# Layer 0's depthwise 3x3: two taps on TensorE, four on VectorE, three scaled on ScalarE and added up on GpSimd

## Chip, core and metric

One core of a Trainium2 chip. The metric is the device time of one execution of the whole program in microseconds. The program has four layers; the change touches layer 0 alone.

## What is computed

Layer 0 takes `x` (16 images, 96 channels, 56 by 56 pixels) to 576 hidden channels, runs a depthwise 3x3 over them, and comes back to 96:

```python
logits = _conv1x1(x, w_mask) + b_mask
mask = (logits >= 0)
mask_dilate = _maxpool3x3(mask)
pooled = jnp.mean(x, axis=(2, 3))
vector = ...                                   # per image, the upper half of 576 channel scores
h = relu(bn1(_conv1x1(x, w_pw1))) * mask_dilate * vector
h = relu(bnd(_dwconv3x3(h, w_dw))) * mask * vector
h = bn2(_conv1x1(h, w_pw2)) * mask
return x + h
```

The other layers (a state-space scan, two Fourier mixers with float8 feed-forwards) follow in phases of their own, with a barrier between phases.

## The kernel before

`layer0_phase` works image by image (`b`, 16 of them). The 576 hidden channels are five tiles `t` of 128, 128, 128, 128 and 64 partitions (`HT`), the 3136 pixels are `NCH` = 7 chunks of 8 rows (448 columns). A step `u` is one chunk of one tile, 35 per image. The 3x3 goes by units of two chunks (16 rows, 896 columns); the seventh chunk is a unit by itself, so a tile has three pair units and a single one, an image 20 units (`G`).

What happens to a step: PE makes the up product of the chunk into `psU`, two buffers (`up_product`); ACT applies scale, bias and Relu into the ring `up` of five (`up_norm`, L493); POOL multiplies by the dilated mask into the padded `grid` (L535). For a unit, PE then adds the first three taps into `psD` by products with diagonal matrices `diag` (L451), one chunk after the other; DVE adds the other six taps to `psD` with one `scalar_tensor_tensor` each (L646, `wdw` holds the weights); ACT empties `psD` into `h2` with scale, bias and Relu (L514). `psD` has room for two units, so PE's taps of a unit wait until ACT has emptied the unit two before.

The way back to 96 channels is done while the next image is in its tile 0: for each chunk PE sums the five tiles of `h2` into `psO`, one buffer (`down`, L427), ACT copies it with scale and bias (`down` of ACT, L484), DVE multiplies by the mask and adds `x` (L630, L632). In tiles 2 and 3 PE also makes the mask logits of the next image (L421), one chunk behind each unit from the tenth, and DVE thresholds them (`mask_chunk`, L609); after tile 3 DVE dilates that mask in four instructions (L617 to L623) and copies the next image's gates (L603).

Every engine runs its own list in the order in which it is written; semaphores alone couple them. A count is kept for each: `dw_tap` counts DVE's tap instructions, `grid_ready` POOL's chunks, `h2_ready` the emptied units. All loops over images are written as: first image, seven turns of two, last image. On PE and ACT the up product and the up step of a chunk stand four steps ahead of the taps (`BEHIND` = 4).

Of the kernel before, what the change touches and what calls it, by code (L numbers as in the profile page):

```python
# [15 lines left out]
C = 96  # L16
# [23 lines left out]
def after(q):  # L40

    return q + 1 + AHEAD

def room(q, depth):

    return q + 1 + AHEAD - depth
# [240 lines left out]
HT = [(0, 128), (128, 128), (256, 128), (384, 128), (512, 64)]  # L288
NT = len(HT)
UP = 5  # L290
TAPS_PE = 3

def layer0_phase(nc, B, x_dram, w, x1_dram):

    with Phase(nc, "l0") as p:
        x = [p.sb(f"x{s}", [C, L]) for s in range(2)]
        pooled = p.sb("pooled", [C, B])
        wsal = p.sb("wsal", [C, HID])
# [103 lines left out]
        def _(pe):  # L403
# [32 lines left out]
            def image(b, s, i, first=False, last=False):  # L436
                for u in range(Q + BEHIND):
                    if u < Q and (first or u >= BEHIND):
                        up_product(b, s, u)
                    if u >= Q and not last:  # L440
                        up_product(b + 1, 1 - s, u - Q)
                    if 0 <= u - DOWN_AT < NCH and not first:
                        down(b - 1, 1 - s, u - DOWN_AT)
                    if u >= BEHIND:
                        t, c = divmod(u - BEHIND, NCH)
                        q = b * Q + u - BEHIND
                        pe.wait_ge(grid_ready, after(q + (c < NCH - 1)))
                        pe.wait_ge(h2_ready, room(b * G + t * GT + c // 2, 2))
                        for k in range(TAPS_PE):
                            r0 = 8 * c + k // 3  # L450
                            mm = pe.matmul(psD[:, c % 4, :, 0:W], diag[:, t, k], grid[:, (t + s * NT) % 2, r0:r0 + 8, k % 3:k % 3 + W],  # L451
                                           start=k == 0, stop=k == TAPS_PE - 1)
                        mm.then_inc(dw_psum, 1)
# [11 lines left out]

        @block.scalar
        def _(act):
            for sem in (up_ready, h2_ready, o_affine):
                act.sem_inc(sem, AHEAD)
            act.wait_ge(pooled_done, after(B - 1))  # L470
            act.activation(pooled[:], pooled[:], ACT.Copy, scale=1.0 / L).then_inc(acs, 1)
            act.wait_ge(pes, 1)
            act.activation(score[:].rearrange("p (k n) -> p k n", k=2), psD[0:B].rearrange("p s a b -> p s (a b)")[:, 0:2, 0:HID // 2], ACT.Sigmoid).then_inc(acs, 1)
            act.wait_ge(const, 16 * NC0)
            act.activation(tmp[:, :, 0:1], par[:, :, 3:4], ACT.Sqrt, bias=eps_col[:]).then_inc(acs, 1)
            act.activation(tmp[:, :, 2:3], par[:, :, 7:8], ACT.Sqrt, bias=eps_col[:]).then_inc(acs, 1)
            act.activation(tmp2[:, 0:1], par2[:, 3:4], ACT.Sqrt, bias=eps_col[0:C]).then_inc(acs, 1)
            act.wait_ge(dv, ALL_DONE)

            def down(b, s, c):  # L480
                if c == 0:
                    act.wait_ge(stored, 16 * b + 16)
                act.wait_ge(o_psum, after(b * NCH + c))
                act.activation(out[:, c * CH:(c + 1) * CH], psO[0:C, 0:CH], ACT.Identity, scale=aff2[:, 0:1], bias=aff2[:, 1:2]).then_inc(o_affine, 1)  # L484

            def up_norm(b, s, u):
                t, c = divmod(u, NCH)
                n = HT[t][1]
                if u == 0:
                    act.wait_ge(cur_ready, after(b))  # L490
                act.wait_ge(up_psum, after(b * Q + u))
                act.wait_ge(grid_ready, room(b * Q + u, UP))
                act.activation(up[0:n, u % UP].rearrange("p r w -> p (r w)"), psU[0:n, (u + s) % 2, 0:CH], ACT.Relu,  # L493
                               scale=cur[s][0:n, 0, t:t + 1], bias=cur[s][0:n, 1, t:t + 1]).then_inc(up_ready, 1)

            def image(b, s, i, first=False, last=False):
                for u in range(Q + NORM2):
                    if u < Q and (first or u >= BEHIND):
                        up_norm(b, s, u)
                    if Q <= u < Q + BEHIND and not last:  # L500
                        up_norm(b + 1, 1 - s, u - Q)
                    if 0 <= u - DOWN_AT < NCH and not first:
                        down(b - 1, 1 - s, u - DOWN_AT)

                    if u >= NORM2:
                        t, c = divmod(u - NORM2, NCH)
                        n = HT[t][1]
                        if c % 2 == 0 and c < NCH - 1:
                            continue
                        lo, nc_ = c - c % 2, 1 + c % 2  # L510
                        act.wait_ge(dw_tap, (b * G + t * GT + c // 2 + 1) * TAPS_DVE + AHEAD)
                        if t == 0:
                            act.wait_ge(o_psum, after((b - 1) * NCH + c))
                        act.activation(h2[0:n, t, lo * CH:(c + 1) * CH].rearrange("p (r w) -> p r w", w=W),  # L514
                                       psD[0:n, lo % 4:lo % 4 + nc_, :, 0:W].rearrange("p s r w -> p (s r) w"), ACT.Relu,
                                       scale=cur[s][0:n, 2, t:t + 1], bias=cur[s][0:n, 3, t:t + 1]).then_inc(h2_ready, 1)
            images_of_three(act, B, image)
            for c in range(NCH):
                down(B - 1, 1, c)

        @block.gpsimd
        def _(pool):
            pool.sem_inc(grid_ready, AHEAD)
            pool.wait_ge(dv, ALL_DONE)

            def image(b, s, i):
                pool.wait_ge(dil_ready, after(4 * b + 3))
                for t in range(NT):
                    n = HT[t][1]

                    pool.wait_ge(dw_tap, (b * G + t * GT - GT) * TAPS_DVE + AHEAD)
                    for c in range(NCH):
                        u = t * NCH + c
                        pool.wait_ge(up_ready, after(b * Q + u))
                        pool.tensor_tensor(grid[0:n, (t + s * NT) % 2, 1 + 8 * c:9 + 8 * c, 1:W + 1], up[0:n, u % UP],  # L535
                                           dil[0:n, s, 8 * c:8 * c + 8], ALU.mult).then_inc(grid_ready, 1)
            with pool.Fori(0, B // 2) as i:
                for s in range(2):
                    image(2 * i + s, s, i)

        @block.vector
        def _(v):
# [91 lines left out]
            def image(b, s, i, first=False, last=False):  # L634
                for t in range(NT):
                    for lo in range(0, NCH, 2):
# [2 lines left out]
                        q = b * G + t * GT + lo // 2  # L639
                        v.wait_ge(dw_psum, after(b * Q + t * NCH + chunks[-1]))  # L640
                        a = psD[:, lo % 4:lo % 4 + nc_, :, 0:W].rearrange("p s r w -> p (s r) w")
                        for n, k in enumerate(range(TAPS_PE, 9)):
                            if n:
                                v.wait_ge(dw_tap, after(q * TAPS_DVE + n - 1))
# [1953 lines left out]
```

## Time and profile before

| | |
|---|---|
| median of 3 runs | 27301.1 us (27282.5 to 27319.03) |
| the profiled execution: time, span | 27321.28 us, 27319.5 us |
| the stage of this change (loop over the images) | about 199 us to 3133 us of the span |
| busy over the whole span: PE, DVE, ACT, POOL | 77%, 82%, 47%, 56% |

The profile is one execution. Engines: PE is TensorE, DVE is VectorE, ACT is ScalarE, POOL is GpSimd. "Idle before" in a row is the time in which the engine had nothing running ahead of it, with the instruction that released it. A float32 matmul of 448 columns leaves two records, so the three taps of one chunk are "x6". L numbers are lines of the kernel before.

### The profile page before, as it was taken

To read this page: it belongs to the slowest core of one execution; us is meant where nothing else is said; L and a number is where in the kernel's file an instruction comes from. 1 tells how busy PE (TensorE), PEld (TensorE's weight loads), DVE (VectorE), ACT (ScalarE), POOL (GpSimd) and SP (SyncE) were. 2 spreads that over 40 slices of the span, in tenths; PEclk is the share of its full clock that TensorE was granted. 3 is DMA by queue.
4 is the path that set the end of the run, shared out by engine and by line. 5 is a ranking of instruction groups with operands and counts; after the bars stand their busy time and mean duration, and the time that the engine had idled before them with its cause. 6 is when DMAs were issued, how large, how long until landed. Compare 5 with 4: busy or idle time off the path is not lost. (4 is left out here: it accounts for less than half of the span.)

```text
span 27319.5 us, 288429 instructions
## 1 busy us (share of the span) xinstructions
PE 21075.0 (77%) x72027; PEld 10581.8 (39%) x72027; DVE 22328.0 (82%) x22077; ACT 12969.2 (47%) x16503; POOL 15249.4 (56%) x8804
## 2 busy tenths in 40 slices
PE   6888899776777777777777777777777368978888
PEld 2333344222333333333333333333333123575575
DVE  7778620888999999999999999999999763475676
ACT  1222331986444444444444444444444245555556
POOL 1222100002999999999999999999999420002003
PEclk9999999888999999999999999999999789987988
DMA  1000264777888888888888888888888893345435
GB/s 40 15 11 15 66 130 96 229 238 221 199 196 199 197 200 199 196 200 197 199 199 195 200 197 199 199 195 199 198 198 200 221 242 85 99 94 82 113 80 87
DMA packets 1999824, 4320.32 MB, mean 158 GB/s; under 512 B 654263, under 2 KB 927447, under 8 KB 1945722
## 3 DMA queue, kind: packets, MB, share of 16 engines
q1 hardware_dynamic: 1962586, 4162.02, 67.2%
q10 hardware_dynamic: 36096, 147.74, 1.6%
q14 instruction: 994, 8.14, 0.1%
q8 instruction: 148, 2.42, 0.0%
HBM read 3507.55 MB, written 801.75 MB: 158 GB/s over the span
## 5 line engine op out<-in xcount | busy, mean ns | idle before, releaser
L1515 POOL TENSOR_TENSOR scan_c_then_hc<-scan_h,scan_c_then_hc 128x784 f32<-128x784 f32 x6144 | 11210.8, 1848 | 623.5 <-DVE scan_h L1484 617.8
L1372 PE MATMUL scan_psY<-scan_c_then_hc,scan_ident 128*128 128x512 f32 (+1 forms) x24576 | 8950.2, 496 | 5.4 <-ACT scan_y L1429 4.7
L1419 ACT ACTIVATE scan_da<-scan_dt,scan_at 128x784 f32<-128x784 f32 x4608 | 4345.9, 943 | 3982.0 <-DVE scan_h L1484 3982.0
L1484 DVE TENSOR_TENSOR_SCAN scan_h<-scan_da,scan_h,scan_psB 128x784 f32<-128x784 f32 x3456 | 6231.3, 1830 | 0.0
L1359 PE MATMUL scan_psB<-scan_brow,scan_sel 96*128 96x512 bf16 (+1 forms) x12288 | 2876.6, 337 | 3816.5 <-DVE scan_h L1484 3742.7
L1372 PEld LDWEIGHTS scan_psY<-scan_c_then_hc,scan_ident 128*128 128x128 f32 x24576 | 4376.6, 192 | 3682.2 <-issue 3020.4
L1507 POOL TENSOR_TENSOR scan_b_then_db<-scan_u,scan_b_then_db 128x784 f32<-128x784 f32 x1536 | 2847.8, 1854 | 3903.1 <-ACT scan_b_then_db L1407 3748.5
L1465 DVE TENSOR_TENSOR scan_psB<-scan_u,scan_psB 128x784 f32<-128x784 f32 x4608 | 4281.2, 958 | 273.1 <-PE scan_psB L1359 216.2
L1359 PEld LDWEIGHTS scan_psB<-scan_brow,scan_sel 96*128 96x128 bf16 x12288 | 840.3, 98 | 5843.6 <-DVE scan_h L1484 5522.7
L646 DVE SCALAR_TENSOR_TENSOR l_psD<-l_grid,l_wdw,l_psD 128x896 f32<-128x896 f32 (+1 forms) x1920 | 1985.0, 1039 | 582.6 <-PE l_psD L451 525.6
L2370 POOL TENSOR_TENSOR output_tiny<-output_bq 128x1 f32<-128x1 f32 x224 | 95.0, 424 | 4216.7 <-DVE output_h L2422 4216.7
L1407 ACT ACTIVATE scan_b_then_db<-scan_psB 128x784 f32<-128x784 f32 x1536 | 1264.6, 823 | 2481.1 <-PE scan_psB L1359 2481.1
L1484 DVE TENSOR_TENSOR_SCAN scan_h<-scan_psB,scan_h,scan_b_then_db 128x784 f32<-128x784 f32 x1152 | 2097.9, 1821 | 0.0
L1484 DVE TENSOR_TENSOR_SCAN scan_h<-scan_da,scan_psB 128x784 f32<-128x784 f32 x1152 | 2008.1, 1770 | 0.0
L535 POOL TENSOR_TENSOR l_grid<-l_up,l_dil 128x448 f32<-128x448 f32 (+1 forms) x560 | 626.7, 1125 | 2445.1 <-ACT l_up L493 2238.7
L1419 ACT ACTIVATE scan_psB<-scan_dt,scan_at 128x784 f32<-128x784 f32 x1536 | 1409.8, 918 | 1131.3 <-DVE scan_h L1484 1131.3
L451 PE MATMUL l_psD<-l_grid,l_diag 128*128 128x448 f32 x3360 | 1510.9, 588 | 229.1 <-ACT l_h L514 224.8
L1053 PE MATMUL dt_psT<-dt_raw,dt_wdt 128*128 128x448 f32 x1344 | 757.4, 714 | 463.1 <-ACT dt_raw L1073 463.0
L451 PEld LDWEIGHTS l_psD<-l_grid,l_diag 128*128 128x128 f32 x3360 | 657.8, 204 | 1040.8 <-issue 767.3
L873 PE MATMUL conv_ps<-conv_x,conv_band 112*112 112x424 f32 (+3 forms) x2688 | 982.6, 528 | 31.6 <-DMA conv_band<-dw_pad 31.6
L514 ACT ACTIVATE l_h<-l_psD,l_cur 128x896 f32<-128x896 f32 (+1 forms) x320 | 320.8, 1002 | 1287.7 <-DVE l_psD L646 1286.5
L855 DVE MEMSET conv_pad<- 1x1 f32 x96 | 5.7, 59 | 944.6 <-ACT conv_o L888 943.5
(247 smaller groups left out, 25945.6 us busy)
## 6 DMA issues: line engine op xcount, KB each, us to landing
scan_c_then_hc<-bc_rows SPq DMA_DIRECT2D x3072, 784.0 KB, 9.0
scan_dt<-dt SPq DMA_DIRECT2D x384, 392.0 KB
scan_u<-u SPq DMA_DIRECT2D x384, 392.0 KB
dt<-dt_dt SPq DMA_DIRECT2D x96, 896.0 KB, 4.0
u<-dt_u SPq DMA_DIRECT2D x96, 896.0 KB, 5.9
spectrum_y<-first_step SPq DMA_DIRECT2D x64, 1218.0 KB
y<-scan_y ACTq DMA_DIRECT2D x192, 392.0 KB, 8.3
scan_brow<-b_rows SPq DMA_DIRECT2D x384, 147.0 KB
```

The costliest lines, as they stand in the source:

```text
L451: mm = pe.matmul(psD[:, c % 4, :, 0:W], diag[:, t, k], grid[:, (t + s * NT) % 2, r0:r0 + 8, k % 3:k % 3 + W], start=k == 0, stop=k == TAPS ...
L646: v.scalar_tensor_tensor(a, grid[:, (t + s * NT) % 2, r0:r0 + 8 * nc_, k % 3:k % 3 + W], wdw[:, t, k:k + 1], a, ALU.mult, ALU.add).then_in ...
L873: mm = pe.matmul(out[:, :, lo:lo + n_], band[s][:, k], x[s][:, bs, lo + d:lo + d + n_], start=j == 0, stop=j == KSZ - 1)
L1053: mm = pe.matmul(psT[:, m % 2, t, 0:CH], wdt[:, m // NCH, t], raw[:, r, half], start=True, stop=True)
L1359: mm = pe.matmul(psB[:, out, lo:hi], sel[d][:, n, :], brow[d][:, t0 + lo:t0 + hi], start=True, stop=True)
L1372: mm = pe.matmul(psY[:, lo:hi], ident[:], hc[:, i % CR, lo:hi], start=n == 0 and d == 0, stop=n == NS - 1)
L1407: act.activation(bsb[:], psB[:, slot(d * G + g, SECOND), 0:SC], ACT.Copy).then_inc(bsb_ready, 1)
L1419: act.activation(out, dt[d][:, t0:t0 + SC], ACT.Exp, bias=0.0, scale=at[d][:, n:n + 1]).then_inc(da_ready, 1)
L1465: dve.tensor_tensor(db, u[d][:, t0:t0 + SC], db, ALU.mult).then_inc(db_ready, 1)
L1484: dve.tensor_tensor_scan(h[:, n, way], decay[:, way], db[:, way], 0.0 if c == 0 else h[:, n, last:last + 1], ALU.mult, ALU.add).then_inc(h ...
L1507: pool.tensor_tensor(bsb[:], u[d][:, t0:t0 + SC], bsb[:], ALU.mult).then_inc(dbsb_ready, 1)
L1515: pool.tensor_tensor(c, h[:, n], c, ALU.mult).then_inc(hc_ready, 1)
```

## The change

Of the nine taps, PE keeps two (k = 0, 1) and DVE four (k = 2 to 5). ACT makes the other three (k = 6 to 8) with a Copy whose scale is the weight: the first into `tap_sum`, two buffers that alternate by unit, the other two into `taps`, one buffer each. POOL adds the two `taps` into `tap_sum`, and DVE adds `tap_sum` to `psD` as the last step of a unit. `dw_tap` now counts five steps per unit (`STEPS`). In ACT's step the instruction that empties PSUM (`norm2`) stands before the taps (`scaled_taps`). POOL's list is now written four steps ahead for the mask product, followed by the unit's adds. PE does both up products of a pair before the pair's taps. To make room, five small tensors of the prologue (`wsal`, `bsal`, `score`, `left`, `gate`) now lie inside `h2`, and `diag` holds 10 matrices in place of 15.

```diff
-TAPS_PE = 3
+TAPS_PE = 2
+TAPS_ACT = 3
...
+        tap_sum = p.sb("tap_sum", [128, 2, 16, W])
+        taps = p.sb("taps", [128, TAPS_ACT - 1, 16, W])
...
+        TAPS_DVE = 9 - TAPS_PE - TAPS_ACT
+        STEPS = TAPS_DVE + 1
-        NORM2 = BEHIND + 1
+        NORM2 = 2
...
+        def unit_ending(u):
+            t, c = divmod(u, NCH)
+            if c % 2 == 0 and c < NCH - 1:
+                return None
+            return t, c - c % 2, 1 + c % 2, t * GT + c // 2
...
+                        if c % 2 or c == NCH - 1:
+                            pe.wait_ge(grid_ready, after(b * Q + u - BEHIND + (c < NCH - 1)))
+                            pe.wait_ge(h2_ready, room(b * G + t * GT + c // 2, 2))
+                            for cc in range(c - c % 2, c + 1):
+                                for k in range(TAPS_PE):
...
+            def scaled_taps(b, s, unit):
+                t, lo, nc_, g = unit
+                q = b * G + g
+                act.wait_ge(grid_ready, after(b * Q + t * NCH + min(lo + nc_, NCH - 1)))
+                for n in range(TAPS_ACT):
+                    k = 9 - TAPS_ACT + n
+                    if n == 0:
+                        act.wait_ge(dw_tap, (q - 1) * STEPS + AHEAD)
+                    else:
+                        act.wait_ge(tap_added, (q - 1) * (TAPS_ACT - 1) + n + AHEAD)
+                    r0 = 8 * lo + k // 3
+                    dst = taps[:, n - 1, 0:8 * nc_] if n else tap_sum[:, g % 2, 0:8 * nc_]
+                    act.activation(dst, grid[:, (t + s * NT) % 2, r0:r0 + 8 * nc_, k % 3:k % 3 + W], ACT.Copy,
+                                   scale=wdw[:, t, k:k + 1]).then_inc(tap_ready, 1)
...
             def image(b, s, i, first=False, last=False):
...
+                for u in range(Q + NORM2 * last):
+                    if u + BEHIND < Q:
+                        up_norm(b, s, u + BEHIND)
+                    elif not last:
+                        up_norm(b + 1, 1 - s, u + BEHIND - Q)
+                    if u >= NORM2 and unit_ending(u - NORM2):
+                        norm2(b, s, unit_ending(u - NORM2))
+                    if u < NORM2 and not first and unit_ending(u - NORM2 + Q):
+                        norm2(b - 1, 1 - s, unit_ending(u - NORM2 + Q))
+                    if u + 1 < Q and unit_ending(u + 1):
+                        scaled_taps(b, s, unit_ending(u + 1))
+                    if u < NCH and not first:
+                        down(b - 1, 1 - s, u)
...
+            def add_taps(b, unit):
+                t, lo, nc_, g = unit
+                q = b * G + g
+                for n in range(1, TAPS_ACT):
+                    pool.wait_ge(tap_ready, q * TAPS_ACT + n + 1 + AHEAD)
+                    if n > 1:
+                        pool.wait_ge(tap_added, q * (TAPS_ACT - 1) + n - 1 + AHEAD)
+                    acc = tap_sum[:, g % 2, 0:8 * nc_]
+                    pool.tensor_tensor(acc, acc, taps[:, n - 1, 0:8 * nc_], ALU.add).then_inc(tap_added, 1)
+
+            def image(b, s, i, first=False, last=False):
...
+                for u in range(Q):
+                    if u + BEHIND < Q:
+                        masked(b, s, u + BEHIND)
+                    elif not last:
+                        masked(b + 1, 1 - s, u + BEHIND - Q)
+                    if unit_ending(u):
+                        add_taps(b, unit_ending(u))
...
-                        for n, k in enumerate(range(TAPS_PE, 9)):
+                        for n, k in enumerate(range(TAPS_PE, TAPS_PE + TAPS_DVE)):
...
+                        v.wait_ge(tap_added, (q + 1) * (TAPS_ACT - 1) + AHEAD)
+                        v.wait_ge(dw_tap, after(q * STEPS + TAPS_DVE - 1))
+                        v.tensor_tensor(a, tap_sum[:, (t * GT + lo // 2) % 2, 0:8 * nc_], a, ALU.add).then_inc(dw_tap, 1)
```

ACT's list in tile 1 of the first image, before: L493 is the up step, L514 empties a unit.

```order
L493 ACTIVATE l_up<-l_psU,l_cur 128x448 x2
L514 ACTIVATE l_h<-l_psD,l_cur 128x896
L493 ACTIVATE l_up<-l_psU,l_cur 128x448 x2
L514 ACTIVATE l_h<-l_psD,l_cur 128x896
L493 ACTIVATE l_up<-l_psU,l_cur 128x448
L514 ACTIVATE l_h<-l_psD,l_cur 128x448
```

The same place on ACT in the change: L507 is the up step, L531 empties a unit, L522 are the three scaled taps.

```order
L507 ACTIVATE l_up<-l_psU,l_cur 128x448
L522 ACTIVATE l_tap_sum<-l_grid,l_wdw 128x896
L522 ACTIVATE l_taps<-l_grid,l_wdw 128x896 x2
L507 ACTIVATE l_up<-l_psU,l_cur 128x448
L531 ACTIVATE l_h<-l_psD,l_cur 128x896
L507 ACTIVATE l_up<-l_psU,l_cur 128x448
L522 ACTIVATE l_tap_sum<-l_grid,l_wdw 128x896
L522 ACTIVATE l_taps<-l_grid,l_wdw 128x896 x2
L507 ACTIVATE l_up<-l_psU,l_cur 128x448
L531 ACTIVATE l_h<-l_psD,l_cur 128x896
L522 ACTIVATE l_tap_sum<-l_grid,l_wdw 128x448
L522 ACTIVATE l_taps<-l_grid,l_wdw 128x448 x2
```

Three taps now stand between the up steps, and the up step that feeds POOL's second chunk of a pair comes behind the three taps of that pair's unit.

POOL's list for a tile, before: the seven mask products of a tile and nothing else.

```order
L535 TENSOR_TENSOR l_grid<-l_up,l_dil 128x8x56
L534 REGISTER_ALU
L535 TENSOR_TENSOR l_grid<-l_up,l_dil 128x8x56
L534 REGISTER_ALU
L535 TENSOR_TENSOR l_grid<-l_up,l_dil 128x8x56
```

POOL's list for a tile in the change: L570 is the mask product, L581 an add of a scaled tap.

```order
L570 TENSOR_TENSOR l_grid<-l_up,l_dil 128x8x56 x2
L581 TENSOR_TENSOR l_tap_sum<-l_tap_sum,l_taps 128x896 x2
L570 TENSOR_TENSOR l_grid<-l_up,l_dil 128x8x56 x2
L581 TENSOR_TENSOR l_tap_sum<-l_tap_sum,l_taps 128x896 x2
L570 TENSOR_TENSOR l_grid<-l_up,l_dil 128x8x56 x2
L581 TENSOR_TENSOR l_tap_sum<-l_tap_sum,l_taps 128x896 x2
L570 TENSOR_TENSOR l_grid<-l_up,l_dil 128x8x56
L581 TENSOR_TENSOR l_tap_sum<-l_tap_sum,l_taps 128x448 x2
```

The adds of a unit stand behind the mask product of the chunk four steps ahead.

## Rows read from the trace of the kernel before

**Rows 1.** Windows, 500 to 2500 us: busy of PE, PEld, DVE, ACT, POOL; clock, DMA.

```profile
500.00:2500.00 2000.00, 1733.83 (x3991) 746.37 (x3991) 1587.91 (x1612) 527.26 (x679) 431.27 (x383) 0.91 0.05 14
```

**Rows 2.** One line's instructions, L603: durations, first and last start.

```profile
L603 DVE COPY l_cur<-l_affg x16: 171/994/997, 179.3 to 2895.8; 128x20 f32 x14, 128x20 f32<-128x20 f32 x2
```

**Rows 3.** DVE timeline, one image: start, length (us), line; idle before.

```profile
1253.74 0.99 DVE L603 COPY l_cur<-l_affg 128x20 f32 x1
...
1270.79 11.33 DVE L646 SCALAR_TENSOR_TENSOR l_psD<-l_grid,l_wdw,l_psD 128x896 f32<-128x896 f32 x12 [2.02 <-PE l_psD L451]
1292.51 7.12 DVE L646 SCALAR_TENSOR_TENSOR l_psD<-l_grid,l_wdw,l_psD 128x896 f32<-128x896 f32 x6 [10.38 <-PE l_psD L451]
...
1306.77 7.11 DVE L646 SCALAR_TENSOR_TENSOR l_psD<-l_grid,l_wdw,l_psD 128x896 f32<-128x896 f32 x6 [4.78 <-PE l_psD L451]
...
1334.65 0.62 DVE L630 TENSOR_TENSOR l_out<-l_out,l_mask 96x448 f32<-96x448 f32 x1
...
1335.85 25.35 DVE L646 SCALAR_TENSOR_TENSOR l_psD<-l_grid,l_wdw,l_psD 128x896 f32<-128x896 f32 x24
1366.19 14.13 DVE L646 SCALAR_TENSOR_TENSOR l_psD<-l_grid,l_wdw,l_psD 128x896 f32<-128x896 f32 x12 [4.99 <-PE l_psD L451]
...
1398.26 7.11 DVE L646 SCALAR_TENSOR_TENSOR l_psD<-l_grid,l_wdw,l_psD 128x896 f32<-128x896 f32 x6 [4.93 <-PE l_psD L451]
...
1425.61 0.68 DVE L609 TENSOR_SCALAR l_mask<-l_psM,l_bmask 128x448 bf16<-128x448 f32 x1
...
1434.89 0.99 DVE L603 COPY l_cur<-l_affg 128x20 f32 x1
```

**Rows 4.** PE timeline of the same image, pieces of tiles 0, 1 and 3.

```profile
1320.84 0.92 PE L434 MATMUL l_psU<-l_x,l_wup 96*128 96x448 f32 x2
1321.59 4.09 PE L427 MATMUL l_psO<-l_h,l_wdown 128*96 128x448 f32 x10
1325.61 2.52 PE L451 MATMUL l_psD<-l_grid,l_diag 128*128 128x448 f32 x6
1327.97 0.92 PE L434 MATMUL l_psU<-l_x,l_wup 96*128 96x448 f32 x2
...
1358.17 4.85 PE L451 MATMUL l_psD<-l_grid,l_diag 128*128 128x448 f32 x6 [3.74 <-ACT l_h L514]
1362.81 1.09 PE L434 MATMUL l_psU<-l_x,l_wup 96*128 96x448 f32 x2
...
1388.57 1.86 PE L421 MATMUL l_psM<-l_x,l_wmask 96*128 96x448 f32 x2 [3.58 <-DVE l_mask L609]
```

**Rows 5.** ACT timeline of the same image, tile 1.

```profile
1342.98 1.10 ACT L514 ACTIVATE l_h<-l_psD,l_cur 128x896 f32<-128x896 f32 x1 [6.25 <-DVE l_psD L646]
1343.98 1.33 ACT L493 ACTIVATE l_up<-l_psU,l_cur 128x448 f32<-128x448 f32 x2
1350.00 1.10 ACT L514 ACTIVATE l_h<-l_psD,l_cur 128x896 f32<-128x896 f32 x1 [4.69 <-DVE l_psD L646]
```

**Rows 6.** POOL timeline of the same image, tile 1, then beside the dilation.

```profile
1344.77 2.03 POOL L535 TENSOR_TENSOR l_grid<-l_up,l_dil 128x448 f32<-128x448 f32 x2 [6.54 <-ACT l_up L493]
...
1430.73 2.58 POOL L535 TENSOR_TENSOR l_grid<-l_up,l_dil 64x448 f32<-64x448 f32 x1 [3.79 <-ACT l_up L493]
```

**Rows 7.** Single lines' instructions, L646 and L493: ns min/median/max.

```profile
L646 DVE SCALAR_TENSOR_TENSOR l_psD<-l_grid,l_wdw,l_psD x1920: 678/1156/1157, 216.1 to 3094.2; 128x896 f32<-128x896 f32 x144, 128x448 f32<-128x448 f32 x48
...
L493 ACT ACTIVATE l_up<-l_psU,l_cur x560: 707/720/726, 199.1 to 3070.4; 128x448 f32<-128x448 f32 x150, 64x448 f32<-64x448 f32 x37
```

**Rows 8.** The page's groups of the scan: count, busy, mean ns, idle.

```profile
L1515 POOL TENSOR_TENSOR scan_c_then_hc<-scan_h,scan_c_then_hc 128x784 f32<-128x784 f32 x6144 | 11210.8, 1848 | 623.5 <-DVE scan_h L1484 617.8
...
L1419 ACT ACTIVATE scan_da<-scan_dt,scan_at 128x784 f32<-128x784 f32 x4608 | 4345.9, 943 | 3982.0 <-DVE scan_h L1484 3982.0
...
L1465 DVE TENSOR_TENSOR scan_psB<-scan_u,scan_psB 128x784 f32<-128x784 f32 x4608 | 4281.2, 958 | 273.1 <-PE scan_psB L1359 216.2
```

**Rows 9.** One line's instructions, L623: ns min/median/max.

```profile
L623 DVE TENSOR_TENSOR l_dil<-l_dil,l_wide x16: 1791/2505/2507, 203.9 to 2893.4; 128x3136 bf16<-128x3136 bf16 x16
```

More of the change, by code:

```diff
@@ L352, in layer0_phase @@
         dw_tap = p.sem("dw_tap")
+        tap_ready = p.sem("tap_ready")
+        tap_added = p.sem("tap_added")
         h2_ready = p.sem("h2_ready")
@@ L445, in image @@
                         t, c = divmod(u - BEHIND, NCH)
[L446 to L453, printed above, removed]
+                        if c % 2 or c == NCH - 1:
[3 more added lines that the diff above has]
+                                for k in range(TAPS_PE):
+                                    r0 = 8 * cc + k // 3
+                                    mm = pe.matmul(psD[:, cc % 4, :, 0:W], diag[:, t, k], grid[:, (t + s * NT) % 2, r0:r0 + 8, k % 3:k % 3 + W],
+                                                   start=k == 0, stop=k == TAPS_PE - 1)
+                                mm.then_inc(dw_psum, 1)
                         k = t * GT + c // 2 - MASK_AT
@@ L467, in _ @@
         def _(act):
-            for sem in (up_ready, h2_ready, o_affine):
+            for sem in (up_ready, h2_ready, o_affine, tap_ready):
                 act.sem_inc(sem, AHEAD)
@@ new lines, in norm2 @@
+            def norm2(b, s, unit):
+                t, lo, nc_, g = unit
+                n = HT[t][1]
+                act.wait_ge(dw_tap, (b * G + g + 1) * STEPS + AHEAD)
+                if t == 0:
+                    act.wait_ge(o_psum, after((b - 1) * NCH + lo + nc_ - 1))
+                act.activation(h2[0:n, t, lo * CH:(lo + nc_) * CH].rearrange("p (r w) -> p r w", w=W),
+                               psD[0:n, lo % 4:lo % 4 + nc_, :, 0:W].rearrange("p s r w -> p (s r) w"), ACT.Relu,
+                               scale=cur[s][0:n, 2, t:t + 1], bias=cur[s][0:n, 3, t:t + 1]).then_inc(h2_ready, 1)
@@ L496, in image @@
             def image(b, s, i, first=False, last=False):
-                for u in range(Q + NORM2):
-                    if u < Q and (first or u >= BEHIND):
+                if first:
+                    for u in range(BEHIND):
                         up_norm(b, s, u)
[L500 to L516, printed above, removed]
@@ L522, in _ @@
         def _(pool):
-            pool.sem_inc(grid_ready, AHEAD)
+            for sem in (grid_ready, tap_added):
+                pool.sem_inc(sem, AHEAD)
             pool.wait_ge(dv, ALL_DONE)
[L526 to L536, printed above, removed]
@@ L537, in _, with masked @@
-            with pool.Fori(0, B // 2) as i:
-                for s in range(2):
-                    image(2 * i + s, s, i)
+            def masked(b, s, u):
+                t, c = divmod(u, NCH)
+                n = HT[t][1]
+                if u == 0:
+                    pool.wait_ge(dil_ready, after(4 * b + 3))
+                if c == 0:
+                    pool.wait_ge(dw_tap, (b * G + t * GT - GT) * STEPS + AHEAD)
+                pool.wait_ge(up_ready, after(b * Q + u))
+                pool.tensor_tensor(grid[0:n, (t + s * NT) % 2, 1 + 8 * c:9 + 8 * c, 1:W + 1], up[0:n, u % UP],
+                                   dil[0:n, s, 8 * c:8 * c + 8], ALU.mult).then_inc(grid_ready, 1)
@@ new lines, in image @@
+            def image(b, s, i, first=False, last=False):
+                if first:
+                    for u in range(BEHIND):
+                        masked(b, s, u)
+                for u in range(Q):
[5 more added lines that the diff above has]
+                        add_taps(b, unit_ending(u))
+            images_of_three(pool, B, image)
```

14 lines of the change are left out of this document (7 added, 7 removed).

## Prediction

> **What bounds the kernel now.** I began with the busy shares in windows: from 500 to 2500 us, all inside layer 0, PE is busy 1734 of 2000 us, DVE 1588, ACT 527, POOL 431, and the granted clock is 0.91 [rows 1]. Nobody is saturated; two engines are near it. The period comes next: the gates' copy runs once per image, 16 times from 179.3 to 2895.8 us [rows 2], so 15 periods of 181.1 us. Then the timeline of DVE over one period (1253.74 to 1434.89 us) [rows 3]. The reader is to see where DVE stops: 2.02 us in tile 4, 10.38 ahead of tile 0, twice 4.78 inside it, 4.99 and 4.93 ahead of tiles 2 and 3: with a last 0.2 some 32 of 181 us. The rest, 149 us, is work.
>
> I cut the period at DVE's last tap of tiles 4, 0 and 3. Tile 0: from 1270.79 + 11.33 = 1282.1 to 1334.65, 52.5 us. Tiles 1 to 3: to 1425.61, 91.0. Dilation, gates and tile 4: the other 37.7 [rows 3]. Tile 0 belongs to PE, which does the `down` of the last image there: per chunk up product 0.75, `down` 4.02, three taps 2.36 (from start to start), 7.13 [rows 4]; twice that is the 14.26 us from 1292.51 to 1306.77, between two units of DVE [rows 3]. The other tiles belong to DVE: a pair unit takes 7.02 us (ACT empties them at 1342.98 and 1350.00) [rows 5], which is six taps of 1156 ns [rows 7] and the gaps.
>
> **The change part by part.** Unit durations first.
> - DVE drops two taps of a unit (pair: 1.17 each with the gap; single 0.70 from 678 ns) [rows 7] and gets one `tensor_tensor` on `psD`. The nearest row is L1465, PSUM and SBUF in, 784 columns, 958 ns [rows 8]; 112 columns more at (1156 - 678)/448 = 1.07 ns give 1.08 us; bounds 0.96 and 1.16. A pair unit becomes 4 x 1.17 + 1.08 = 5.76 us, a single one 3.4, a tile 20.7 in place of 25.35 (three pairs and a single in one row of 24) [rows 3].
> - PE drops one tap of 0.75 us per chunk: 35 x 0.75 = 26 us of its work per image at full clock.
> - ACT gets three taps per unit. Nearest row: L1419, SBUF to SBUF with a scale of its own per partition, 784 columns, 943 ns [rows 8]; scaled by the 0.85 ns per column between L514 at 1.10 (896 columns) and an up step at 0.72 (448) [rows 5, 7]: 1.04 us for a pair (bounds 0.94 and 1.10), 0.66 for a single. Back to back they overlap by some 0.1 (two up steps take 1.33).
> - POOL gets two adds per unit. Nearest row: L1515, float32, 784 columns, 1848 ns [rows 8], so 1848 x 896/784 = 2.11 us, 1.06 for a single; bounds 1.85 (nothing for the extra columns) and 2.58 (what a mask product of otherwise 1.01 takes beside the dilation) [rows 6].
>
> By work alone no one is at its end: a tile is 20.7 us of DVE and about 22 of POOL (7 mask products of 1.01, two of 2.03 [rows 6], six adds of 2.11, two of 1.06), where DVE needed 25.35. So the question is the waits, and I find one ring. `taps` has one buffer per tap, so ACT's third tap of a unit waits for POOL's second add of the unit before. The next up step stands behind that tap; POOL's mask product of that chunk waits for the up step; and POOL's adds of this unit stand behind that mask product. Once round: tap 0.94 (start to start), up step 0.72, hand-over 0.07 (POOL starts at 1344.77, the up step ends at 1343.98 + 0.72) [rows 5 to 7], mask product 1.01, adds 2 x 2.11, two waits 0.1: **7.1 us per pair unit**, against 5.76 of DVE's work. A single unit: 0.57 + 0.72 + 0.07 + 1.01 + 2.12 + 0.1 = 4.6. The unit behind a single one meets the emptying of a unit (L514) in front of its taps: 7.7. A tile: 7.7 + 2 x 7.1 + 4.6 = 26.5 us, more than the 25.35 that the undisturbed tile 1 takes now. The saving in DVE's work goes into this ring; what is left to gain is idle time.
>
> Per image:
> - Tile 0: POOL's ring (7.1) is inside PE's 14.26 - 2 x 0.75 = 12.75 per pair. The head stays: the first unit waits for PE's second `down`, that for ACT's first, and that now stands behind three taps. From DVE's last tap of tile 4: third tap till 0.4, `down` copy till 1.1, product 4.09, four tap products 3.0, 8.2 us; with part of it at the slower clock seen after waits, 10. I take 9 (now 10.38). Then 2 x 12.75, and the last two units with three outputs (four instructions of 0.62 to a pair, two to a single [rows 3]; the last output lies behind the cut): 5.76 + 2.5 + 3.4 = 11.7. Sum 46.2 (52.5): -6.3.
> - Tile 1: the ring starts a little ahead: 26.0. Tiles 2 and 3: 26.5 each, and 2.0 each for the mask product, which waits for DVE's threshold of the chunk before and holds back the up products behind it on PE (that wait is 3.6 us before 1388.57 [rows 4], and ends in the 4.93 of tile 3 [rows 3]). Sum 83.0 (91.0): -8.0.
> - Dilation and tile 4: from 1425.61 to the first tap at 1434.89 + 0.92, 10.2 [rows 3], the first unit 5.76. Dilation and POOL disturb each other: POOL's product took 2.58 where it takes 1.01 [rows 6], DVE's L623 2505 ns at the median where 1791 is its least [rows 9]. POOL now has adds of 2.1 us there; I take 3.7 more. The unit after next follows in 1.0 (emptying) + 0.62 (up step, overlapped) + 2.9 (three taps) + 0.72 + 0.07 + 1.01 + 4.3 + 1.08 = 11.7, the single unit 4.6: 36.0 (37.7): -1.7.
>
> The new period is 165.2 us. Tile 0's 6.3 count 15 times (the first image has no `down`), the other 9.7 16 times: 95 + 155 = 250 us. The smaller `diag` saves 5 steps of the prologue, under 2 us. The profiled execution took 27321.28 us, 20 above the median; a difference carries over, so 27301 - 250 = **27050 us**.
>
> The Trainium skill, SBUF — State Buffer, Who interferes with whom, says that a VectorE instruction with two SBUF inputs and a GpSimd instruction that reads SBUF take turns on a shared port, each for its whole length. The rows of the dilation fit. By it each of four dilation steps can wait for an add of 2.11, 8.4 us in place of my 3.7; that would make 27125. The tap and add instructions on `psD` have one SBUF input each and would not meet it.
>
> **The rivals.**
> - *No ring, work alone bounds.* For it: 20.7 us of DVE work per tile, POOL at 22 only close. Against: the waits as written. Period 46 + 3 x 20.7 + 7 x 0.68 + 10.2 + 20.7 = 143.7; gain 95 + 16 x 31.2 = 594: 26700 us. Chance 0.10.
> - *Ring, and PE late now and then.* After its longer waits PE starts at half clock: three taps from 1358.17 to 1362.81 take 4.6 us after 3.74 idle, 2.36 otherwise [rows 4]. With less work PE waits oftener. If a pair unit becomes 8.0 us in tiles 1 to 4, 12 x 0.9 x 16 = 173 us come back: 27225. The same size if POOL's adds take 2.56. Chance 0.18.
> - *Slower: PE stays at half clock in tiles 1 to 4.* Then six products of 1.55 [rows 4], 9.3 us, bound a pair unit, 2.2 above the ring; 12 x 2.2 x 16 = 422 us against 250 of gain: 27470. The point is 250/192 = 1.3 us, a pair unit of 8.4. Against it: at 9.3 us of work in 9.3 PE would never wait, and in every row of before the clock rose again during unbroken work. Chance 0.10.
> - *The forecast*, ring at 7.1: 0.62, own range 26950 to 27150. Each 0.1 us on an add is 2 x 12 x 16 x 0.1 = 38 us.
>
> **How the numbers follow.** The range leaves out the far ends of the first and third rivals: 26830 to 27280. About 0.2% (55 us) can be told from no change. Faster: the forecast, the first rival and two thirds of the second, 0.82. Same: 0.08. Slower: 0.10.
>
> **What would show it.** In the changed trace: period of the gates' copy near 165 us; in tile 1 DVE's last step of each unit waits for POOL, and POOL's adds start 7.1 us apart; POOL's add 2.11 us, ACT's tap 1.04, DVE's add 1.08; tile 0 units 12.75 apart; POOL busy near 113 us per image (35 x 1.1, 30 adds of 2.11, 10 of 1.06), not bound by work. Wrong would be: adds 5.8 us apart with DVE never idle (no ring); a granted clock under 0.8 with DVE waiting for PE in tile 1 (half clock); adds well over 2.3 us beside DVE's taps.

## The result, and the profile after

| | before | changed |
|---|---|---|
| median of 20 runs each, measured together | 27327.6 us | 27276.6 us |
| lowest and highest | 27282.5, 27357.45 | 27218.08, 27341.88 |
| span of the profiled execution, its clock | 27319.5 us, 0.94 | 27265.0 us, 0.93 |

The ratio is 0.9986, 95% interval 0.9980 to 0.9993: 51 us faster, where 250 were forecast. Layer 0 did end 252 us sooner, and some 200 of them were lost again in code that the change does not touch.

**Layer 0.** The gates' copy, one line's instructions, answers to [rows 2]; under it the windows' row of 500 to 2500 us, which answers to [rows 1].

```profile
L658 DVE COPY l_cur<-l_affg x16: 171/990/993, 177.7 to 2667.9; 128x20 f32 x14, 128x20 f32<-128x20 f32 x2
```

```profile
500.00:2500.00 2000.00, 1654.88 (x3526) 672.82 (x3526) 1583.50 (x1519) 1180.98 (x1463) 1364.69 (x898) 0.86 0.05 15
```

The period is (2667.9 - 177.7)/15 = 166.0 us (181.1 before, 165.2 forecast). DVE is as busy as it was, in a shorter period, and the granted clock fell from 0.91 to 0.86. DVE's timeline over pieces of one image (start, length, idle before), beside [rows 3]:

```profile
1184.97 0.63 DVE L705 TENSOR_TENSOR l_psD<-l_tap_sum,l_psD 128x448 f32<-128x448 f32 x1
1197.10 4.73 DVE L701 SCALAR_TENSOR_TENSOR l_psD<-l_grid,l_wdw,l_psD 128x896 f32<-128x896 f32 x4 [11.50 <-PE l_psD L465]
...
1209.96 4.73 DVE L701 SCALAR_TENSOR_TENSOR l_psD<-l_grid,l_wdw,l_psD 128x896 f32<-128x896 f32 x4 [2.03 <-PE l_psD L465]
...
1234.40 0.61 DVE L685 TENSOR_TENSOR l_out<-l_out,l_mask 96x448 f32<-96x448 f32 x1
...
1241.34 1.10 DVE L705 TENSOR_TENSOR l_psD<-l_tap_sum,l_psD 128x896 f32<-128x896 f32 x1 [0.77 <-POOL l_tap_sum L581]
...
1248.34 1.10 DVE L705 TENSOR_TENSOR l_psD<-l_tap_sum,l_psD 128x896 f32<-128x896 f32 x1 [1.28 <-POOL l_tap_sum L581]
...
1264.55 4.73 DVE L701 SCALAR_TENSOR_TENSOR l_psD<-l_grid,l_wdw,l_psD 128x896 f32<-128x896 f32 x4 [3.85 <-PE l_psD L465]
...
1316.24 0.68 DVE L664 TENSOR_SCALAR l_mask<-l_psM,l_bmask 128x448 bf16<-128x448 f32 x1
...
1321.83 4.54 DVE L676 TENSOR_TENSOR l_dil<-l_wide 128x3136 bf16<-128x3136 bf16 x1
...
1329.89 0.99 DVE L658 COPY l_cur<-l_affg 128x20 f32 x1
...
1352.29 0.63 DVE L705 TENSOR_TENSOR l_psD<-l_tap_sum,l_psD 128x448 f32<-128x448 f32 x1
```

The last step of each unit in tile 1 waits for POOL; the two shown are 7.00 us apart. POOL's own timeline shows the ring, and the single lines' instructions (ns, min/median/max) the new operations:

```profile
1236.96 4.26 POOL L581 TENSOR_TENSOR l_tap_sum<-l_tap_sum,l_taps 128x896 f32<-128x896 f32 x2
...
1242.98 1.04 POOL L570 TENSOR_TENSOR l_grid<-l_up,l_dil 128x448 f32<-128x448 f32 x1 [0.77 <-ACT l_up L507]
1243.98 4.24 POOL L581 TENSOR_TENSOR l_tap_sum<-l_tap_sum,l_taps 128x896 f32<-128x896 f32 x2
```

```profile
L581 POOL TENSOR_TENSOR l_tap_sum<-l_tap_sum,l_taps x640: 1119/2079/3522, 212.0 to 2837.3; 128x896 f32<-128x896 f32 x160
...
L522 ACT ACTIVATE l_taps<-l_grid,l_wdw x640: 657/1032/1046, 208.3 to 2835.9; 128x896 f32<-128x896 f32 x160
...
L705 DVE TENSOR_TENSOR l_psD<-l_tap_sum,l_psD x320: 628/1096/1097, 218.3 to 2842.4; 128x896 f32<-128x896 f32 x160
```

DVE's last step on `psD` starts at 2842.4 us; before, its last tap started at 3094.2 [rows 7]. Layer 0 ends 252 us sooner.

**The loss.** The scan of layer 1 (a later stage: a state-space scan in 47 loop turns) has the same code in both. One line's instructions, PE's product into `scan_psB`, before and then after:

```profile
L1359 PE MATMUL scan_psB<-scan_brow,scan_sel x12288: 277/379/634, 6613.4 to 21518.7; 96*128 96x512 bf16 x199
```

```profile
L1417 PE MATMUL scan_psB<-scan_brow,scan_sel x12288: 277/379/634, 6366.2 to 21475.9; 96*128 96x512 bf16 x199
```

From first to last start it took 14905.3 us before and 15109.7 after: 204 us more for the same 12288 matmuls of the same durations. The changed kernel enters the scan 247 us ahead and leaves it 43 ahead. The waits of PE and DVE over this stretch (total us, times, longest), after:

```profile
PE scan_psB L1417 <- issue: 277.3, 46, 6.8
...
DVE scan_psB L1523 <- PE scan_psB L1417: 477.5, 95, 26.1
```

and before, where PE has no wait on "issue" of this kind:

```profile
DVE scan_psB L1465 <- PE scan_psB L1359: 216.2, 49, 26.5
DVE scan_psB L1465 <- issue: 56.8, 46, 1.7
```

DVE, 97% to 98% busy here, waits 477.5 - 216.2 - 56.8 = 204.5 us more, which is the whole loss. "Issue" means that the engine waited for nothing that the profile shows, and 46 is the number of times that a loop of 47 turns jumps back. The timeline at one jump, after (PE, then DVE), and at one before:

```profile
10136.08 0.83 PE L1417 MATMUL scan_psB<-scan_brow,scan_sel 96*128 96x512 bf16 x2 [5.99 <-issue]
...
10139.71 1.86 DVE L1523 TENSOR_TENSOR scan_psB<-scan_u,scan_psB 128x784 f32<-128x784 f32 x2 [5.40 <-PE scan_psB L1417]
```

```profile
10031.07 1.86 DVE L1465 TENSOR_TENSOR scan_psB<-scan_u,scan_psB 128x784 f32<-128x784 f32 x2 [1.37 <-issue]
```

The page's list of queues has one more sign, transfers of instructions: 148 packets on this queue before, 542 after.

```profile
q8 instruction: 542, 8.88, 0.2%
```

### The profile page after: what moved, and what is told of

Same layout as the page of the kernel before. It is cut to its first block and busy times, and to the rows that moved or that the text cites. A ratio compares the mean times of both kernels' runs of the same rounds, so it can differ in the third digit from the quotient of the medians.

```text
span 27265.0 us, 288925 instructions
## 1 busy us (share of the span) xinstructions
PE 20807.1 (76%) x70907; PEld 10424.8 (38%) x70907; DVE 22117.0 (81%) x21752; ACT 13770.4 (51%) x17463; POOL 16455.0 (60%) x9444
## 3 DMA queue, kind: packets, MB, share of 16 engines
q14 instruction: 1246, 10.21, 0.2%
## 5 line engine op out<-in xcount | busy, mean ns | idle before, releaser
L1417 PE MATMUL scan_psB<-scan_brow,scan_sel 96*128 96x512 bf16 (+1 forms) x12288 | 2906.4, 339 | 3964.9 <-DVE scan_h L1542 3613.5
L1523 DVE TENSOR_TENSOR scan_psB<-scan_u,scan_psB 128x784 f32<-128x784 f32 x4608 | 4263.0, 953 | 477.6 <-PE scan_psB L1417 477.5
L1417 PEld LDWEIGHTS scan_psB<-scan_brow,scan_sel 96*128 96x128 bf16 x12288 | 850.9, 99 | 6004.7 <-DVE scan_h L1542 5366.3
L701 DVE SCALAR_TENSOR_TENSOR l_psD<-l_grid,l_wdw,l_psD 128x896 f32<-128x896 f32 (+1 forms) x1280 | 1328.3, 1038 | 420.7 <-PE l_psD L465 386.5
L581 POOL TENSOR_TENSOR l_tap_sum<-l_tap_sum,l_taps 128x896 f32<-128x896 f32 (+1 forms) x640 | 1220.5, 1907 | 29.2 <-ACT l_taps L522 1.2
L465 PE MATMUL l_psD<-l_grid,l_diag 128*128 128x448 f32 x2240 | 1100.8, 639 | 154.0 <-ACT l_h L531 136.8
L570 POOL TENSOR_TENSOR l_grid<-l_up,l_dil 128x448 f32<-128x448 f32 (+1 forms) x560 | 620.5, 1108 | 987.0 <-ACT l_up L507 773.5
L465 PEld LDWEIGHTS l_psD<-l_grid,l_diag 128*128 128x128 f32 x2240 | 481.4, 225 | 775.5 <-issue 521.2
L522 ACT ACTIVATE l_taps<-l_grid,l_wdw 128x896 f32<-128x896 f32 (+1 forms) x640 | 590.2, 944 | 364.6 <-POOL l_tap_sum L581 364.1
```

The lines of the kernel that those rows point to most:

```text
L465: mm = pe.matmul(psD[:, cc % 4, :, 0:W], diag[:, t, k], grid[:, (t + s * NT) % 2, r0:r0 + 8, k % 3:k % 3 + W], start=k == 0, stop=k == TAP ...
L581: pool.tensor_tensor(acc, acc, taps[:, n - 1, 0:8 * nc_], ALU.add).then_inc(tap_added, 1)
L1417: mm = pe.matmul(psB[:, out, lo:hi], sel[d][:, n, :], brow[d][:, t0 + lo:t0 + hi], start=True, stop=True)
L1523: dve.tensor_tensor(db, u[d][:, t0:t0 + SC], db, ALU.mult).then_inc(db_ready, 1)
```

## The experiments

The theory: the scan loop of PE has 1750 instructions in the compiled program, and layer 0 lies ahead of it. The change took 623 instructions from PE's list, so the loop starts at instruction 6331 in place of 6954. The page of the Trainium skill that bears on it is Runtime: NRT & Kernel Launch, section Instruction fetch mechanics: instructions are fetched in blocks of 256, and a taken branch whose target isn't at hand forces a fetch before the engine goes on. Counted in such blocks the loop starts 42 past a multiple of 256 before, and 187 past after. The packets on the queue above, 148 and 542, agree with more such fetches; whether the place decides is for the runs to show. If it does, empty instructions ahead of it (a semaphore increment that nobody waits for, in layer 0's prologue, outside the loops) must move the 200 us about. The rival: the scan suffers from what layer 0 now does, or from starting sooner.

**A filler of 111 brings the changed kernel back to 42 past.**

```diff
+            for _ in range(111):
+                pe.sem_inc(filler, 1)
```

> The changed kernel with 111 semaphore increments added on PE ahead of layer 0's work, where PE waits some 100 us anyway; nothing else changes. In the compiled program the scan's loop on PE (1750 instructions) then starts 42 instructions behind a multiple of 256, as in the kernel before; in the changed kernel it is 187. Theory 1 (the 200 us lost in the scan come from where PE's scan loop lies in its instruction stream): PE's issue waits of 6 us at each of 46 turns go, the scan takes 14904 us again in place of 15108, the program 27265 - 200 = 27065 us. Rival (the loss comes from POOL's, ACT's or DVE's shifted code or from the memory layout, PE only shows it): scan stays at 15108, program at 27265.

Measured: 27129.25 us, ratio 0.9934 (0.9922 to 0.9947). 111 instructions that do nothing make the changed kernel 147 us faster. (Fillers shift the line numbers by 3 to 7; L1420 is L1417 of the changed kernel.)

```profile
L1420 PE MATMUL scan_psB<-scan_brow,scan_sel x12288: 277/379/634, 6368.3 to 21318.2; 96*128 96x512 bf16 x199
```

The scan takes 14949.9 us, and PE's issue waits are gone. It starts as early as in the changed kernel (6368.3 and 6366.2 us) after the same layer 0, so both halves of the rival fall. But the theory's 14904 and 27065 us were not reached: 45 us are still missing in the scan. ACT's timeline shows where: it has a stall of its own. ACT's list is the same in the changed kernel, where the stall does not show beside PE's.

```profile
10109.46 0.82 ACT L1468 ACTIVATE scan_b_then_db<-scan_psB 128x784 f32<-128x784 f32 x1 [6.18 <-issue]
```

**A filler of 52 puts it 239 past.** The control: instructions are added here too, but the loop comes to a place that should not help.

```diff
+            for _ in range(52):
+                pe.sem_inc(filler, 1)
```

Measured: 27273.91 us, ratio 0.9985 (0.9976 to 0.9993), the scan 15113.6 us. As the changed kernel. The filler of 111, measured together with this one, is 145 us faster.

**The kernel before with a filler of 145, 187 past.** Nothing of the change is in it.

```diff
+            for _ in range(145):
+                pe.sem_inc(filler, 1)
```

> The kernel before with 145 such increments on PE: its scan loop then starts 187 behind a multiple of 256, as in the changed kernel, and layer 0 is untouched. Theory 1: issue waits of 6 us on PE at each turn appear, the scan takes about 15100 us, the program 27301 + 200 = 27500 us, slower than before. Rival (the other engines' code or the memory layout): no change, 27300.

Measured: 27516.33 us, ratio 1.0074 (1.0061 to 1.0087), the scan 15105.2 us, with the changed kernel's stall:

```profile
PE scan_psB L1362 <- issue: 273.6, 46, 6.6
```

The run with a filler of 52, which has the change and the stall as this one does, is 242 us faster (27273.91): that is what the change is worth when the scan stalls in both. The rival has fallen: 145 empty instructions alone cost 207 us.

This run also shows something in layer 0. In the kernel before, PE has the same kind of wait at the six jumps of layer 0's own loop, 20.3 us on "issue" in all (about 3.4 each); with the filler of 145 these waits are gone, the last gates' copy starts at 2875.6 us in place of 2895.8, and DVE's last tap at 3073.9 in place of 3094.2. Against this layer 0 the changed kernel's last step (2842.4) comes 231.5 us sooner, not 252. So some 20 of the 252 us may come from the place of layer 0's loop and not from how the taps are divided. How stays open: six images become 3.5 us shorter (181.2 to 177.7), and they are not the ones that hold PE's waits.

**How sharp is the place: fillers of 121 and 191.** Both on the changed kernel, as above with another number.

> The changed kernel with 121 empty instructions on PE in place of 111: the scan loop of 1750 instructions starts 52 past a multiple of 256, so it touches eight blocks of 256 and not seven. Theory (seven blocks stay loaded over a turn, eight don't): the 6 us per turn are back in full with ten more empty instructions, about 27275 us, scan 15110 us, PE waiting on issue once per turn. Rival (the start's distance matters gradually, or something other than blocks of 256 decides): as with 111, 27130 us and scan 14950, or a value between.

> The changed kernel with 191 empty instructions on PE: the scan loop starts 122 past a multiple of 256. It was free of the stall at 42 and 52 past (27130 us, scan 14950) and had it at 187 and 239 past (27275, scan 15110). 
Measured: 27126.2 us, ratio 0.9920 (0.9906 to 0.9933), scan 14946.2 us at 52 past; 27276.94 us, ratio 0.9984 (0.9973 to 0.9995), scan 15108.9 us at 122 past. Each of my two rules for the place missed: at 52 past the loop touches eight blocks and not seven, and does not stall; at 122 past it ends 80 into a block, less than half, and does. Free are 42 and 52, stalled 122, 187 and 239. It is all or nothing in all five, but where between 52 and 122 the step lies, and why there, stays open. The transfers of instructions on q8 go with it: 92 packets with fillers of 111 and 121, 148 in the kernel before, and 524, 534, 542 and 545 in the stalled ones (fillers of 52 and 191, the changed kernel, the kernel before with 145).

**ACT's list filled up as well.** The run also has POOL's adds first (below); the one to compare it with has that and PE's filler of 111.

```diff
+            for _ in range(110):
+                act.sem_inc(filler, 1)
```

> The changed kernel with POOL's adds ahead of the mask product, and 111 empty instructions on PE in layer 0's prologue, which put PE's scan loop 42 instructions past a multiple of 256, where it stood before the change. Theory (the 6 us per loop turn depend on the place alone, and the cut ring is a thing apart): the two gains add up, 27222 - 147 = about 27075 us, ratio about 0.991 to before; PE's issue waits in the scan gone, ACT's of 6 us once per turn in their place, gates period 162. Rival (the filler helped the changed layer 0 itself): gates period other than 162, sum not met. Rival (the scan slowed because layer 0 ended at another moment): 27220 us, no gain over the run without filler.

> As the run with adds first and 111 empty instructions on PE, and 110 empty instructions on ACT's list in layer 0 as well. The change made ACT's list 402 instructions longer ahead of the scan; with 110 more it is 512, so ACT's loop stands where it stood before, counted in blocks of 256. Theory (ACT's wait of 6.2 us per turn on issue is the same thing as PE's): the first to last start of PE's scan products falls from 14950 to about 14905 us as before the change, 45 us less, about 27035 us. Rival (ACT's wait comes from elsewhere, its length or a transfer): no change, about 27075 us, and ACT still waits 50 us on issue between 10000 and 14000 us.

Measured: 27063.93 us, ratio 0.9894 (0.9876 to 0.9912), without ACT's filler, scan 14947.2 us; 27022.08 us, ratio 0.9883 (0.9867 to 0.9898), with it:

```profile
L1422 PE MATMUL scan_psB<-scan_brow,scan_sel x12288: 277/379/634, 6306.6 to 21208.7; 96*128 96x512 bf16 x199
```

14902.1 us, the scan of before. ACT's stall is gone and the last 45 us are back. The sum of the two gains held in the first run (27075 forecast). A second queue of instruction transfers, q14, goes with ACT's list: 994 packets before, 1246 in the changed kernel and with PE's filler alone, 1044 here; so ACT's transfers were up in the changed kernel already. This version is 308 us faster than before and the best here; the filler on POOL below adds nothing to it.

**POOL's list too.** POOL still waits once per jump, in this run as in the kernel before:

```profile
POOL scan_b_then_db L1570 <- issue: 146.4, 46, 3.9
```

```diff
+            for _ in range(146):
+                pool.sem_inc(filler, 1)
```

> The version with adds first, 111 empty instructions on PE and 110 on ACT, and 146 more on POOL in layer 0's prologue, so that POOL's scan loop of 332 instructions starts at a multiple of 256 (it stood 220 past before the change, 110 past in the changed kernel). Theory (POOL's wait of 3.2 us per turn on issue, 146 us in 46 in the last run, is also the place of the loop, and it is on the path when PE's and ACT's are gone): the wait is gone and the scan shortens by 1 to 2 us per turn, 45 to 90 us, about 26930 to 26980 us. Rival (POOL's wait lies beside DVE's own once per turn): the wait may go, the time stays within 20 us of 27022. Second rival (POOL waits at the turn wherever the loop stands): wait and time as they were.

Measured: 27014.54 us, ratio 0.9884 (0.9866 to 0.9902), scan 14904.7 us, and POOL's wait is there at a multiple of 256 too:

```profile
POOL scan_b_then_db L1572 <- issue: 150.2, 46, 3.9
```

The second rival held: POOL's wait is there at all three places tried (220, 110 and 0 past). The Trainium skill, Runtime: NRT & Kernel Launch, Instruction fetch mechanics, gives most engines room for 512 instructions, by which a loop of 332 would have fitted if POOL is one of them; the measurement decides, and it waits all the same.

**The ring cut: adds ahead of the mask product.** In the changed kernel, POOL's list alone is reordered.

```diff
                 for u in range(Q):
+                    if unit_ending(u):
+                        add_taps(b, unit_ending(u))
                     if u + BEHIND < Q:
                         masked(b, s, u + BEHIND)
                     elif not last:
                         masked(b + 1, 1 - s, u + BEHIND - Q)
-                    if unit_ending(u):
-                        add_taps(b, unit_ending(u))
```

> The changed kernel, with one edit on POOL: the two adds of a unit stand ahead of the mask product of the chunk four steps on, not behind it. The ring (third tap, up step, mask product, two adds) is then cut: the third tap waits for the second add of the unit before, and the second add for the third tap, 0.94 + 2.11 us a round. Theory (the ring bounds tiles 1 to 4 at 7.1 us per pair unit): pair units fall to POOL's work of 2 x 1.01 + 2 x 2.11 = 6.3 us, the period of the gates' copy from 166.0 to about 155 us, layer 0 ends some 170 us sooner, the program at about 27100. Rival (POOL's adds are slow beside DVE, or PE at half clock bounds, and the ring is not what holds): the period stays within 2 us of 166.

Measured: 27221.75 us, ratio 0.9971 (0.9963 to 0.9980); PE's loop is at 187 past here, so the stall is in it as in the changed kernel. The copy of the gates and DVE's timeline in tiles 1 and 2:

```profile
L658 DVE COPY l_cur<-l_affg x16: 172/2029/2032, 176.8 to 2602.9; 128x20 f32 x14, 128x20 f32<-128x20 f32 x2
```

```profile
1203.16 2.40 DVE L687 TENSOR_TENSOR l_out<-l_out,l_x 96x448 f32<-96x448 f32 x1
1205.49 4.71 DVE L701 SCALAR_TENSOR_TENSOR l_psD<-l_grid,l_wdw,l_psD 128x896 f32<-128x896 f32 x4
...
1211.24 4.72 DVE L701 SCALAR_TENSOR_TENSOR l_psD<-l_grid,l_wdw,l_psD 128x896 f32<-128x896 f32 x4
...
1218.37 4.73 DVE L701 SCALAR_TENSOR_TENSOR l_psD<-l_grid,l_wdw,l_psD 128x896 f32<-128x896 f32 x4 [1.28 <-PE l_psD L465]
...
1231.64 4.73 DVE L701 SCALAR_TENSOR_TENSOR l_psD<-l_grid,l_wdw,l_psD 128x896 f32<-128x896 f32 x4 [3.98 <-PE l_psD L465]
```

The ring was real: without it the first units of tile 1 come 5.75 us apart and DVE no longer waits for POOL. But the period falls from 166.0 to (2602.9 - 176.8)/15 = 161.7 us only, not to 155. The reason is how little DVE had waited for POOL. Its waits in the changed kernel, 500 to 2500 us, that is 12 images:

```profile
DVE l_psD L701 <- PE l_psD L465: 299.3, 84, 12.1
...
DVE l_psD L705 <- POOL l_tap_sum L581: 79.9, 102, 1.3
```

Per image 6.6 us of waiting for POOL could go, while the 24.8 for PE only became 23.1 with the adds first (285.5 us in this window at a period of 161.7). Of the 6.6 some 4 came back as longer DVE work: 1583.50 us busy in 2000 at a period of 166.0 is 131.4 per image, and now it is 135.3:

```profile
500.00:2500.00 2000.00, 1658.31 (x3624) 683.48 (x3623) 1672.88 (x1551) 1197.26 (x1492) 1423.18 (x917) 0.87 0.05 15
```

The third unit of tile 1 and the first of tile 2 wait for PE, whose timeline ahead of tile 2 reads

```profile
1225.41 6.19 PE L465 MATMUL l_psD<-l_grid,l_diag 128*128 128x448 f32 x8 [3.32 <-ACT l_h L531]
...
1232.94 3.17 PE L465 MATMUL l_psD<-l_grid,l_diag 128*128 128x448 f32 x8
```

PE waits for ACT to empty `psD`, and the eight matmuls behind that wait take 6.19 us where the next eight take 3.17. The longer DVE work is in `out` and `cur`, which DVE writes in SBUF: the last product of an output takes 1.34 us at the median and 2.40 in the row above, beside POOL's adds, where it took 0.62 in the kernel before, and the gates' copy 2.03 in place of 0.99.

**The order in ACT's step undone.** In the changed kernel, the taps stand ahead of the instruction that empties `psD`.

```diff
+                    if u + 1 < Q and unit_ending(u + 1):
+                        scaled_taps(b, s, unit_ending(u + 1))
                     if u >= NORM2 and unit_ending(u - NORM2):
                         norm2(b, s, unit_ending(u - NORM2))
...
-                    if u + 1 < Q and unit_ending(u + 1):
-                        scaled_taps(b, s, unit_ending(u + 1))
```

> The changed kernel with one part of it undone: in ACT's step the three scaled taps stand ahead of the instruction that empties PSUM. The two meet in one step twice per tile (steps 0 and 5 of 7), and no instruction count changes, so the scan stays as it is in the changed kernel. Theory A (POOL's ring bounds tiles 1 to 4, the emptying has slack of a unit): the taps come 1.1 us sooner there and the emptying 3 us later, period of the gates within 2 us of 166.0, time within 30 us of 27276. Theory B (psD has two buffers, PE's taps of the unit after next wait for the emptying): 3 us of delay reach DVE up to twice per tile, up to 30 us per image, 480 us: 27300 to 27750 us, gates period 168 to 196.

Measured: 27606.8 us, ratio 1.0102 (1.0084 to 1.0119), and the scan as in the changed kernel (15106.9 us). Theory B holds. (The expectation that no count changes was wrong: ACT's compiled list is 18 instructions shorter. Only layer 0's period is compared here, and PE's list is the same.) The period is (2982.4 - 178.0)/15 = 187.0 us, 21 more than the changed kernel's. Timelines of ACT, PE and DVE at the first unit of a tile:

```profile
1244.60 1.03 ACT L522 ACTIVATE l_tap_sum<-l_grid,l_wdw 128x896 f32<-128x896 f32 x1
1245.54 1.96 ACT L522 ACTIVATE l_taps<-l_grid,l_wdw 128x896 f32<-128x896 f32 x2
1247.40 1.08 ACT L531 ACTIVATE l_h<-l_psD,l_cur 128x896 f32<-128x896 f32 x1
```

```profile
1248.53 4.97 PE L465 MATMUL l_psD<-l_grid,l_diag 128*128 128x448 f32 x8 [3.85 <-ACT l_h L531]
```

```profile
1253.54 4.73 DVE L701 SCALAR_TENSOR_TENSOR l_psD<-l_grid,l_wdw,l_psD 128x896 f32<-128x896 f32 x4 [7.43 <-PE l_psD L465]
```

Three taps (2.8 us) ahead of the emptying, PE waits for it 3.85 us, then takes 4.97 for eight matmuls, and DVE idles 7.43. The difference to the changed kernel, 21.0 x 15 = 315 us, is more than the 252 that the change saves in layer 0: with this order undone layer 0 is slower than before (187.0 us an image against 181.1), and with the scan's stall the whole is 1% slower.

## Why the prediction failed, step by step

- *"A difference carries over, so 27301 - 250"*: this step failed. The difference did not carry over. The text priced each instruction in layer 0 and took the rest of the program as fixed, as its code is. But its place in each engine's instruction list is no part of its code: the scan took 204 us more and ate most of the 252; the filler of 111 takes 160 us off the scan again (147 off the program), the ones on ACT the other 45.
- *The ring, 7.1 us*: right, POOL's adds start 7.00 to 7.02 us apart in tile 1, and from the third pair of tile 1 to that of tile 2 it is 26.5 us, as forecast for a tile. But DVE waits for the ring only 6.6 us per image, and 24.8 for PE. Add 2.08 to 2.13 us (forecast 2.11), tap 1.03 (1.04), DVE's add 1.10 (1.08). The first rival, work alone, is wrong even for the kernel without the ring: 161.7 us, where it gave 143.7.
- *Tile 0, 46.2 us*: 1185.60 to 1234.40 is 48.8. Units are 12.86 apart (12.75), but the head is 11.50 of idle and not 9. The term was 2.6 us too small.
- *Tiles 1 to 3, 83.0*: 1234.40 to 1316.24, 81.8. The waits at the tiles' starts are there (3.85), but behind one of them POOL is ahead and DVE catches up, its pair units coming 5.8 us apart at first.
- *Dilation and tile 4, 36.0*: 1316.24 to 1352.92, 36.7. From the last threshold to the gates' copy it took 13.65 us, and 9.28 in [rows 3]: 4.4 more, where 3.7 were assumed. The third step took 4.54 us where it took 1.79, beside two adds that take 5.66 in place of 4.24; the second, beside which POOL was idle but for 0.3 us, took 1.85 as before. The rule of the Trainium skill, SBUF — State Buffer, Who interferes with whom, agrees with these rows, but the 8.4 us worked out from it did not come, as not every step meets an add.
- Sum: 167.3 for this image and 166.0 in the mean, 165.2 forecast. The last gates' copy comes 228 us sooner, the last 24 are saved behind it: 252, where 250 were forecast.
- *Luck*: that 252 stands so near 250 is in part chance. The terms missed by +2.6, -1.2 and +0.7 us per image and partly cancel, and some 20 us may be the place of layer 0's loop, which the text put at nothing. The changed kernel's 27276.6 us also lies just inside the stated range (26830 to 27280), but that end stood for PE being late in layer 0, and not for a loss in the scan. The chances given for "faster" add up to 0.84, not 0.82.
- *PE late or at half clock* (second and third rival): the granted clock did fall to 0.86, and behind waits PE does start slow; but in the image shown it costs mainly at tile starts and in tile 0's head, and no pair unit of 8.0 or 9.3 us appeared inside a tile.

## What to carry to other kernels

A change in one phase moves every later loop within its engine's instruction list, and a long loop can gain or lose by that alone: here the program lost about 4 us per turn, 204 in 46. After any change that adds or removes instructions, compare the untouched phases first; where one differs, look for "issue" once per turn, and put a few empty instructions ahead of the loop before judging the change. In a list that serves several engines, put the instruction that frees a buffer ahead of those that only fill one.

## What the runs showed of the hardware

- A jump back to a loop's start can stall an engine: in the scan by 6.0 us on PE, 6.2 on ACT, 3.2 on POOL and 1.2 on DVE (277.3, 146.4 and 56.8 us in 46 for PE, POOL and DVE), and in layer 0 of the kernel before by 3.4 on PE (20.3 us in 6). The stall of one engine covers that of another: ACT's 45 us came to light only when PE's was gone.
- For PE's scan loop it depends on the loop's place: with 1750 instructions, free at 42 and 52 past a multiple of 256, full at 122, 187 and 239 past. POOL's loop of 332 waits at 0, 110 and 220 past.
- The empty instructions themselves, placed where PE waits anyway, cost nothing that can be told: the gates' first copy starts between 176.8 and 179.3 us in the kernels without them, and between 178.0 and 179.5 in those with 52 to 367.
